# Spare bf16 matmuls in TensorE's waits, and a new order for clearing, splits and tile comparison, in a feed-forward / attention / feed-forward kernel

**Profiler page.** The page is one execution under the profiler, slowest core; times in us unless marked ns, Lnnn a source line. Parts: engine busy times, 40 slices in busy tenths (PEclk is TensorE's granted clock), DMA queues, the critical chain, the costliest instruction groups (busy, mean ns, idle before and its releaser), DMA issues. The chain is left out here.

```text
span 885.9 us, 15049 instructions
## 1 busy us (share of the span) xinstructions
PE 733.9 (83%) x5692; PEld 639.0 (72%) x5692; DVE 453.0 (51%) x904; ACT 370.0 (42%) x611; POOL 304.9 (34%) x355
## 2 busy tenths in 40 slices
PE   3549999999999528888788887854399999999995
PEld 2329999999999516555556554431299999999995
DVE  7766344634463036757656576266453446344630
ACT  3205444544453101545554546432054445444531
POOL 3043554445322361132221212200535544554223
PEclk9759999999999857889988999887599999999998
DMA  9324554255411223120122010051235443554112
GB/s 331 99 62 129 150 131 115 57 143 133 119 22 19 25 95 144 73 74 23 55 75 78 24 73 27 26 190 28 61 127 149 129 109 68 144 129 115 31 18 24
DMA packets 60068, 80.23 MB, mean 91 GB/s; under 512 B 11140, under 2 KB 46980, under 8 KB 59988
## 3 DMA queue, kind: packets, MB, share of 16 engines
q1 hardware_dynamic: 44660, 60.35, 20.4%
q0 software_dynamic: 15360, 19.23, 11.9%
HBM read 51.72 MB, written 19.01 MB: 80 GB/s over the span
## 5 line engine op out<-in xcount | busy, mean ns | idle before, releaser
L587 DVE SCALAR_TENSOR_TENSOR second_h_lo<-second_ps_h,second_h_hi 128x320 fp32r<-128x320 f32 x128 | 62.9, 492 | 106.7 <-ACT second_h_hi L450 106.7
L587 DVE SCALAR_TENSOR_TENSOR first_h_lo<-first_ps_h,first_h_hi 128x320 fp32r<-128x320 f32 x128 | 62.9, 492 | 106.2 <-ACT first_h_hi L450 106.2
L370 POOL DMA_INDIRECT out_dram<-second_scaled,second_add_now x40 | 69.3, 1731 | 118.1 <-ACT second_scaled L443 115.5
L370 POOL DMA_INDIRECT after_first<-first_scaled,first_add_now x40 | 69.6, 1740 | 116.6 <-ACT first_scaled L443 113.3
L1056 DVE TENSOR_REDUCE at_maxima<-at_ps_front 128x4 f32<-128x512 f32 (+2 forms) x96 | 96.3, 1039 | 16.8 <-PE at_ps_front L1184 16.5
L946 POOL TENSOR_SCALAR_AFFINE_SELECT at_probs<-at_probs 128x512 f32<-128x512 f32 x64 | 40.0, 638 | 173.5 <-ACT at_probs L996 172.7
L996 ACT ACTIVATE at_probs<-at_ps_keys 128x768 f32<-128x768 f32 (+1 forms) x96 | 81.8, 876 | 25.3 <-PE at_ps_keys L1215 23.7
L689 PE MATMUL second_ps_o<-second_w_hi,second_h_hi 128*128 128x256 f32 x320 | 91.2, 285 | 0.0
L689 PE MATMUL first_ps_o<-first_w_hi,first_h_hi 128*128 128x256 f32 x320 | 91.1, 285 | 0.0
L689 PE MATMUL second_ps_o<-second_w_lo,second_h_hi 128*128 128x256 f32 x320 | 90.0, 281 | 0.0
L689 PE MATMUL second_ps_o<-second_w_hi,second_h_lo 128*128 128x256 f32 x320 | 90.0, 281 | 0.0
(11 more groups left out here) (259 smaller groups left out, 1701.5 us busy)
## 6 DMA issues: line engine op xcount, KB each, us to landing
first_w_raw<-in_L_ffn_w_dram SPq DMA_DIRECT2D x16, 1024.0 KB, 9.0
second_w_raw<-in_L_ffn_w_dram SPq DMA_DIRECT2D x16, 1024.0 KB, 6.7
at_q_stack<-at_pre_hi SPq DMA_DIRECT2D x16, 256.0 KB, 2.5
at_k_stack<-at_pre_hi SPq DMA_DIRECT2D x16, 256.0 KB, 2.5
x<-_attn_hidden_states_dram SPq DMA_DIRECT2D x4, 512.0 KB, 5.7
normed_rows<-first_xn SPq DMA_DIRECT2D x4, 512.0 KB, 6.9
x<-after_first SPq DMA_DIRECT2D x4, 512.0 KB, 5.8
at_q_stack<-at_pre_lo SPq DMA_DIRECT2D x8, 256.0 KB, 2.6
```

The costliest lines, as they stand in the source:

```text
L370: pool.indirect_dma_start(sum_rows, bass.IndirectOffsetOnAxis(ap=add_now[par][:, s:s + 1], axis=0), scaled[par][:, s, :], None, bounds_che ...
L587: v.scalar_tensor_tensor(h_lo[:, f, a * HALF:(a + 1) * HALF], ps_h[:, f % 2, a, 0:HALF], 0.0, h_hi[:, f, a * HALF:(a + 1) * HALF].bitcast( ...
```

**Timings so far.**

| what | before |
|---|---|
| time, median of 3 runs | 887.54 us |
| the profiled execution, its own time and its span | 887.7 us, 885.9 us |
| TensorE busy; VectorE; ScalarE; GpSimd | 83%; 51%; 42%; 34% |
| granted clock of TensorE, 30 to 40 us, 40 to 50 us, 50 to 60 us, 60 to 64 us | 0.66, 0.54, 0.50, 0.50 |
| granted clock, 300 to 320 us, 320 to 330 us, 330 to 340 us, 350 to 360 us | 0.59, 0.50, 0.78, 0.50 |
| granted clock, 590 to 595 us, 605 to 610 us, 610 to 640 us (in each 5 us of it), 645 to 650 us | 0.63, 0.74, 0.50, 1.00 |
| the second feed-forward's first indirect gather (628.03 us), and the next ones | 2.50 us, then 0.94 to 0.96 us |
| the same stretch of VectorE: low part of w2 (627.27 us) | 2.29 us |
| first matmuls of the first expert: first feed-forward, second | 64.21 us, 640.07 us |

**Reference program.**

```python
def _moe_forward(x, Wg, w1, w2):            # x: 2048 tokens of 256, 8 experts, top 2, capacity 640
    xr = x.reshape(S, d)
    probs = jax.nn.softmax(xr @ Wg, axis=-1)
    gate_vals, expert_idx = jax.lax.top_k(probs, K)
    ...                                      # position of each token in its expert's list; those past C dropped
    dispatched = xr[dispatch_mask.reshape(-1) % S].reshape(E, C, d)
    h = jax.nn.relu(jnp.einsum('ecd,edf->ecf', dispatched, w1))     # F = 1024
    expert_out = jnp.einsum('ecf,efd->ecd', h, w2)
    ...                                      # rows added back to their tokens, times gate value

def _L0_attn_ref(hidden_states, w_qkv, w_o):                        # 4 batches of 512, 16 heads of 16
    ...
    scores = jnp.einsum('bhqd,bhkd->bhqk', q, k) * scale            # causal mask, softmax
    attn = jnp.einsum('bhqk,bhkd->bhqd', probs, v)
    ...
    return jnp.einsum('bsh,oh->bso', attn, w_o)

x = x + 0.5 * ffn(layernorm(x)); x = x + attn(layernorm(x)); x = x + 0.5 * ffn(layernorm(x))
```

**Patch.**

`spin` issues matmuls of 128x128 bf16 ones by 256 bf16 columns into a PSUM bank that nothing reads before it is overwritten. It is called at the beginning of each feed-forward's TensorE program (10 or 24), before the second chunk of the first one (10), after the logits' transposes (40), between the four parts of the token list (8 each), after the list (60), between the turned batches of the first expert (8 each), and at attention's beginning (60). The token comparison is made in four parts: VectorE compares 8 pairs in one instruction, and GpSimd multiplies by the token number. In the second feed-forward ScalarE's split of the first weights moves behind the exponential, and VectorE's behind the token list. In attention GpSimd clears only the first stack and fills the first ones before the first norm, and the rest after it.

```diff
@@ -189,6 +189,12 @@
 
     def part(self, tile, k):
         return tile[:, 8 * k:8 * k + 8, :].rearrange("p (n i) c -> p n (i c)", n=2)
+
+
+def spin(pe, const, bank, count):
+
+    for _ in range(count):
+        pe.matmul(bank[:, 0:2 * P], const.ones[:], const.pick[:].rearrange("p a c -> p (a c)"), start=True, stop=True)
 
 
 def row_tiles(rows, first, count):
@@ -264,6 +270,7 @@
             tile_no = eb("tile_no", [P, K * T])
             in_tile = eb("in_tile", [P, K * T])
             numbers = eb("numbers", [P, LC])
+            of_tile = eb("of_tile", [P, K * T, LC], F16)
             tokens_of = eb("tokens_of", [P, K * T, LC], F16)
             of_lane = eb("of_lane", [P, K * T, P], F16)
         h_hi = sb("h_hi", [P, FT, CAP], F32R)
@@ -285,6 +292,9 @@
         xn_turned, xn_t_ready = sem("xn_turned"), sem("xn_t_ready")
         wg_clear = sem("wg_clear")
         half_ready, shares_ready, gated = sem("half_ready"), sem("shares_ready"), sem("gated")
+        tiles_ready, tokens_ready = sem("tiles_ready"), sem("tokens_ready")
+        PARTS = 4
+        PART = K * T // PARTS
         logits_t_made, logits_t_kept, logits_made = sem("logits_t_made"), sem("logits_t_kept"), sem("logits_made")
         exp_asked, exp_done = sem("exp_asked"), sem("exp_done")
         taken_ready, positions_made = sem("taken_ready"), sem("positions_made")
@@ -344,6 +354,12 @@
             pool.tensor_tensor(shares[:], exp_out[:], taken[:].rearrange("p e t -> p t e"), ALU.mult).then_inc(shares_ready, 1)
             pool.wait_ge(shares_ready, 1)
             pool.tensor_tensor(shares[:], shares[:], best[:].unsqueeze(2).broadcast_to([P, T, E]), ALU.mult).then_inc(shares_ready, 1)
+            token = const.token1[:].rearrange("p k t -> p (k t)")
+            for h in range(PARTS):
+                part = slice(h * PART, (h + 1) * PART)
+                pool.wait_ge(tiles_ready, h + 1)
+                pool.tensor_tensor(tokens_of[:, part], of_tile[:, part],
+                                   token[:, part].unsqueeze(2).broadcast_to([P, PART, LC]), ALU.mult).then_inc(tokens_ready, 1)
             pool.wait_ge(rows_listed, 1)
             pool.wait_ge(stored, 16 * (T // CHUNK + 1))
             if first_phase:
@@ -416,9 +432,9 @@
                 if first_phase and k == 0 and g + 1 < BATCH:
                     norm.scalar(act, (g + 1) * CHUNK, CHUNK)
 
-                if n == DK:
+                if first_phase and n == DK:
                     split_w1(0, 0)
-                if n == 2 * DK:
+                if first_phase and n == 2 * DK:
                     split_w2(0, 0)
                 act.wait_ge(xn_turned, n + 1)
                 act.activation(xn_t[:, k, g * SEQ:(g + 1) * SEQ], ps_h[:, n // 2 % 2, n % 2, :], ACT.Copy).then_inc(xn_t_ready, 1)
@@ -426,6 +442,9 @@
             act.activation(logits_t[:], ps_o[:, 0, :], ACT.Copy).then_inc(logits_t_kept, 1)
             act.wait_ge(exp_asked, 1)
             act.activation(exp_out[:], exp_in[:], ACT.Exp).then_inc(exp_done, 1)
+            if not first_phase:
+                split_w1(0, 0)
+                split_w2(0, 0)
             if first_phase:
                 for k in range(DK):
                     act.wait_ge(aw.turned, k + 1)
@@ -498,7 +517,8 @@
                     norm.inverses(v, chain, c * CHUNK, CHUNK)
                 norm.rows(v, c * CHUNK, CHUNK, normed[c])
 
-            split_w1(0, 0)
+            if first_phase:
+                split_w1(0, 0)
 
             v.wait_ge(const.ready, 1)
 
@@ -548,10 +568,11 @@
                 chain(v.scalar_tensor_tensor(tile_no[:], position[:], float(a * P), tile_no[:], ALU.is_ge, ALU.add))
             chain(v.scalar_tensor_tensor(in_tile[:], tile_no[:], -float(P), position[:], ALU.mult, ALU.add),
                   v.tensor_tensor(column[:], column[:], tile_no[:], ALU.add))
-            token = const.token1[:].rearrange("p k t -> p (k t)")
             for n in range(K * T):
-                v.tensor_scalar(tokens_of[:, n, :], const.slot_tile[:], column[:, n:n + 1], token[:, n:n + 1],
-                                ALU.is_equal, ALU.mult)
+                if n % PART == 0:
+                    part = slice(n, n + PART)
+                    v.tensor_tensor(of_tile[:, part], const.slot_tile[:].unsqueeze(1).broadcast_to([P, PART, LC]),
+                                    column[:, part].unsqueeze(2).broadcast_to([P, PART, LC]), ALU.is_equal).then_inc(tiles_ready, 1)
                 v.tensor_scalar(of_lane[:, n, :], const.lane[:], in_tile[:, n:n + 1], None, ALU.is_equal).then_inc(lane_ready, 1)
 
             v.wait_ge(list_made, 1)
@@ -615,7 +638,10 @@
                 return last
 
 
+            spin(pe, const, ps_x[:, 1, :], 10 if first_phase else 24)
             for g in range(BATCH):
+                if first_phase and g == 1:
+                    spin(pe, const, ps_x[:, 1, :], 10)
                 pe.wait_ge(normed[g], CHUNK)
                 for k in range(DK):
                     n = DK * g + k
@@ -633,6 +659,7 @@
                 last = pe.transpose(ps_o[:, 1, j * P:(j + 1) * P], logits_t[:, j * P:(j + 1) * P], const.identity[:])
             last.then_inc(logits_made, 1)
 
+            spin(pe, const, ps_x[:, 1, :], 40)
             pe.wait_ge(taken_ready, 1)
             pe.matmul(ps_x[:, 0, 0:E * T], const.earlier[:], taken_bf[:].rearrange("p e t -> p (e t)"), start=True, stop=False)
             pe.matmul(ps_x[:, 0, 0:E * T], const.ones[:], before_bf[:].rearrange("p e t -> p (e t)"),
@@ -645,9 +672,14 @@
                                             const.identity[:])
                     last.then_inc(aw.turned, 1)
             for n in range(K * T):
+                if n % PART == 0:
+                    pe.wait_ge(tokens_ready, n // PART + 1)
                 pe.wait_ge(lane_ready, n + 1)
                 last = pe.matmul(ps_x[:, 1, 0:LC], of_lane[:, n, :], tokens_of[:, n, :], start=(n == 0), stop=(n == K * T - 1))
+                if n % PART == PART - 1 and n < K * T - 1:
+                    spin(pe, const, ps_o[:, 0, :], 8)
             last.then_inc(list_made, 1)
+            spin(pe, const, ps_o[:, 0, :], 60)
 
             def turn_x(i, par, batches):
                 e = 2 * i + par
@@ -693,7 +725,10 @@
                         turn_x(i + par, 1 - par, (2,))
 
             pe.wait_ge(list_kept, 1)
-            turn_x(0, 0, range(len(XB)))
+            for b in range(len(XB)):
+                turn_x(0, 0, (b,))
+                if b + 1 < len(XB):
+                    spin(pe, const, ps_o[:, 0, :], 8)
 
             def pair(i, last):
                 expert(i, 0, False)
@@ -909,12 +944,15 @@
         @block.gpsimd
         def _(pool):
             pool.memset(minus_half[:], -0.5).then_inc(ones_ready, 1)
-            for i in range(STACKS):
+            def clear_stacks(i):
                 pool.memset(flat(q_stack[i][:]).bitcast(F32), 0.0).then_inc(stacks_ready, 1)
                 pool.memset(flat(k_stack[i][:]).bitcast(F32), 1.0).then_inc(stacks_ready, 1)
-                if i < 2:
-                    pool.memset(v_ones[i][:, :, :, HD:], 1.0).then_inc(ones_ready, 1)
-            pool.memset(no_max[:], 0.0).then_inc(stacks_ready, 1)
+
+            def fill_ones(i):
+                pool.memset(v_ones[i][:, :, :, HD:], 1.0).then_inc(ones_ready, 1)
+
+            clear_stacks(0)
+            fill_ones(0)
             chain = Chain(pool, pool_chained)
 
             def normalize(b):
@@ -946,8 +984,14 @@
                 pool.affine_select(block_of, block_of, [[0, GROUP], [1, P]], ALU.is_ge, 0.0, base=0,
                                    channel_multiplier=-1).then_inc(cleared, 1)
 
+            normalize(0)
+            for i in range(1, STACKS):
+                clear_stacks(i)
+            fill_ones(1)
+            pool.memset(no_max[:], 0.0).then_inc(stacks_ready, 1)
+
             for item in PLAN:
-                if item[0] == "normalize":
+                if item[0] == "normalize" and item[1] > 0:
                     normalize(item[1])
                 if item[0] == "keys" and item[2] == 1:
                     for kt in KEY_STEPS[item[3]]:
@@ -972,8 +1016,8 @@
 
             def values_in(b):
                 item = ("values_in", b)
-                if b == 0:
-                    act.wait_ge(ones_ready, 3)
+                if b < 2:
+                    act.wait_ge(ones_ready, b + 2)
                 act.wait_ge(front_made, FRONT_AT[item] + 1)
                 act.activation(v_ones[b % 2][:].rearrange("p q h c -> p (q h) c")[:, :, 0:HD],
                                flat(front_banks(item)).rearrange("p (n c) -> p n c", c=HD), ACT.Copy).then_inc(front_a, 1)
@@ -1249,6 +1293,7 @@
                 last.then_inc(front_made, 1)
 
             pe.wait_ge(const.ready, 1)
+            spin(pe, const, ps_keys[:, 0, :], 60)
             for item in PLAN:
                 what, of = item[0], item[1:]
                 if what != "normalize":
```

**Predicted.** Prologues and attention's beginning were taken as bound by engines handing work on, with TensorE's clock at half, not by TensorE. Savings 6 + 6 + 2 - 1.5 + 3.5 + 2.5 = 18.5 us gave 869 us, range 861 to 878.

**Effect.** Run time went down by 1.3%.

The kernel takes 874.85 us (median of 4 runs, 874.04 to 879.22) against 887.46 us (4 runs of the kernel before in the same comparison): a ratio of 0.9866 (95% interval 0.9832 to 0.9901), 12.6 us less. The forecast was 869.0 us in a range of 861 to 878. The profiled execution took 874.04 us, its span is 872.3 us.

What follows compares the result with a forecast made beforehand.

Steps and rivals of the forecast that it cites:

- The list of tokens: Both feed-forward prologues: one wide comparison per eight pairs in place of 32 pairs of comparisons saves 3 us each, 6 in all.
- The clock in the prologues: Spare matmuls keep TensorE's clock up: 2.5 us per feed-forward at first products, about 1 us for transposes and first logits.
- The logits of the second feed-forward: Second prologue: logits no longer wait for ScalarE's weight split; TensorE's own transposes and logits bound the stretch, 2 us saved.
- The low part of w1 beside the gather: Second feed-forward: the low half of w1 now lies beside the first gather and costs 1 to 2 us.
- Attention, counted at 6 us: Attention's beginning: reciprocal root ahead of the later clearing, 3.5 us, and full clock for rows and stacks, 2.5 us.
- the earlier root: Attention's beginning: reciprocal root can begin 6.5 us earlier; counted at 3.5 us, as VectorE may wait for several later memsets.
- the full clock: Attention's beginning: TensorE's full clock for rows and stacks saves 2.5 us.
- The strongest rival: Spare matmuls delay gathered rows in both feed-forwards, VectorE waits out attention's memsets: 8 us each, near 890 us; slower: 0.02.

**Why the prediction was right, but for attention.**

The main cause of the measured 12.6 us lies in the two feed-forward prologues. Two halves of about equal size make it, each shown by taking it away. With all spare matmuls taken out the kernel saves 6.5 us in place of 12.6, so they are worth 6.1. With the list's comparisons alone put back as they were it also saves 6.5, so the wide comparison, with GpSimd's product behind it, is worth 6.1. By the intervals each of the two is known to about 4 us either way and is clear of zero; that they are equal is not shown. With the second feed-forward's old split order put back the kernel saves 10.2 us, which the intervals do not tell from 12.6; in its trace the logits come 4 us later and the gather is 1 us shorter. Attention's new clearing order gave nothing that the times show.

- The list of tokens, made by one wide comparison for eight, counted at 3 us per feed-forward: from first comparison to gather index it took 12.33 us and now takes 9.34, twice. Right in size.
- The clock in the prologues, counted at 6 us in all, 5 for the two first products and 1 for what is ahead of them: 6.1 us by the run without spare matmuls. The sum was right in part by luck, for its parts were not: between the traces with and without spare matmuls 4.0 us lie in the stretches that begin with the first products and 3.3 us ahead of them. Against the kernel before the second feed-forward's first product fell from 16.53 to 14.35 us, and the stretch from the first matmul of the first feed-forward's experts to attention by 1.69 us. It is not the same in each execution: the same code gave 15.88 us in another trace.
- The logits of the second feed-forward, counted at 2 us: 1.95 us. But the reason was half of it. I said that moving ScalarE's split lets TensorE's own work bound the stretch. Without spare matmuls the move brought 0.6 us (17.8 to 17.2 us from the stage's start); with them 3.9 us (19.8 to 15.8), for with the split in its old place TensorE waited 3 us and its clock fell. And the 24 spare matmuls at the stage's beginning ran at half clock in the changed kernel's trace and held the first transposes back by 0.7 us (5.1 us after the stage's start against 4.4 in traces where some or all of them ran at full clock).
- The low part of w1 beside the gather, counted at 1.5 us of cost: 0.6 us against the kernel before and 1.0 against the changed kernel with the old split order; the second gather took 1.75 us in place of 0.95, the first its 2.50 as before.
- Attention, counted at 6 us (3.5 for the earlier root, 2.5 for the full clock): this is the step that failed. GpSimd's reciprocal root of the norm did begin 0.26 us behind the variance, once the later clearing had moved behind it. But VectorE's next scalar step then stood for 7.50 us beside GpSimd's later memsets, and the rows began 15.2 us after the stage's start where they had begun after 14.7. The spare matmuls were over 7.4 us before the rows' transposes began, and the clock was at half again. With the clearing put back to its old order the kernel took 873.99 us, no slower than 874.85 (0.9829 of its kernel before, against 0.9866). With one wait added, so that the later memsets begin only when the rows are written, it took 866.30 us: the step took 0.17 us, the rows came after 7.8 us, and transposes and first stacks ran at a granted clock of 1.00. The prediction had named the wait on memsets, but took it for a part of the gain and not for all of it. Attention's trace is 1.44 us shorter all the same. The four traces with the new clearing order and no added wait have attention at 273.7 to 275.6 us, the three with the old one at 275.2 to 278.0, while the medians lean the other way; what the order alone is worth stays open within these few us.
- The strongest rival, near 890 us, had the 60 spare matmuls behind the list hold TensorE past the gathered rows, and VectorE wait out every memset in attention. In the changed kernel's second feed-forward the 60 took 6.71 us and ended at 621.08 us, and the first transposes began at 622.50, so they held nothing back. Where they began at half clock, with the old list put back, they took 8.86 us and the transposes followed without a gap. The other half, VectorE waiting out the memsets, came true, but cost only what the new order had given.

The forecast of 869.0 us was 5.9 us too low. The terms other than attention add up to 12.5 us and the kernel saved 12.6, so the 6 us counted for attention are about all of the miss.

The Trainium skill, page "SBUF — State Buffer", section "Who interferes with whom", has a VectorE scalar step in its two-port mode block against GpSimd. In the same section of the Trainium skill a step with two SBUF inputs blocks only against a GpSimd instruction that reads SBUF. The traces agree with both: 7.50 us for the one and 0.16 us for the other beside the same kind of memset; which mode the scalar step ran in, they do not show. By that section of the Trainium skill the later one waits for the whole of the earlier instruction. Here one step waited through five memsets in a row, so for a queue of them the measurement decides.

**What to carry to other kernels.**

Moving GpSimd's bulk work from ahead of a short chain to behind it freed nothing here, as VectorE's side of the chain then ran beside it: make the bulk work wait for the end of the chain, as one wait did here for 7.7 us. Spare matmuls paid where the clock was then used at once, as at an expert's first product (16.5 to 14.4 us, in other traces 15.9); behind a stall of 3 or 7 us the work ran at half clock again, so remove the stall first and look at the granted clock where the real work begins. Count spare matmuls for half clock, as they may begin there: the 24 took 5.28 us and held real work back. Take such a change apart both ways, since parts may need each other: spare matmuls alone saved 3.4 us, and with the rest of the change 6.1, though the intervals do not tell these two apart.

**What the runs showed of the hardware.**

- VectorE's 128x4 scalar step did not get in between GpSimd's memsets, which started 1.75 us apart: it waited 7.49 or 7.50 us, through five of them, in all four traces with the new clearing order as it is, and 0.17 us with the later memsets made to wait. With the old order it was the variance's scalar step that met memsets, and it was let in sooner: 1.89, 1.64 and 0.54 us in three traces. Each of these waits ended just as another memset had begun. That the new memset was a narrower one does not explain it: the wait of 0.54 us ended at 310.40 us, when a full 128x2048 one had begun at 310.32, and the wait of 7.50 us went on past the start of a narrow one (v_ones at 318.16 us). Why is open, as no run varied the memsets.
- TensorE's clock fell in spite of spare matmuls where it then stood still for some us: in attention 0.50 in 320 to 325 us after 7.4 us of standing still, and in the second prologue 0.67 to 0.85 around a wait of 3.1 to 3.4 us.
- The second feed-forward's first product took 14.35 us in three traces of kernels with spare matmuls ahead of it, 15.88 or 15.89 us in three others, and 16.53 and 16.54 us in the two without any: what spare matmuls give there varies, also between traces with the same code in that stage (14.35, 14.35 and 15.88 us).
- VectorE's subtraction for a low part, with both inputs in SBUF, held back GpSimd's indirect gather. The gather that began at 616.01 us beside it ended at 618.51, 0.97 us after the subtraction (615.25 to 617.54 us), and took 2.50 us; with no subtraction beside it a gather took 0.94 to 0.96 us.
